# Expert 0 takes the last two batches by one-hot products, four banks in the last stage, bias rows loaded by the sync engine

## The edit

- The rows that tokens of the last two batches (tiles 28 to 31) send to expert 0 go to a further part of the table. The load of expert 0's rows waits for the 56 transfers of tiles 0 to 27. TensorE adds the late rows from `xa` by products with one-hot matrices of 128x640, four of them, built by VectorE as the router finishes; the four columns beside the rows come from a second, small load, which waits for the last 8 transfers, as the load for expert 1 does.
- Expert 0's `down` products stand behind all its `up` products, and the transposes of expert 1 behind them.
- The last stage writes four banks of PSUM in turn; ScalarE normalises the next group ahead of the Gelus and modulates it one Gelu earlier; TensorE's transposes of the next group stand ahead of `up2` number 2; a copy and a memset of VectorE go.
- At the start the bias rows are split first, the sync engine waits for this and for their store, and loads them; some norm steps change place; the modulation rows of a batch are loaded one step earlier, ahead of the emptying of the table.

```diff
-SLOTS = EXPERTS * TOKENS
+LATE_ROWS = EXPERTS * TOKENS
+SLOTS = LATE_ROWS + TOKENS
+LATEG = len(GROUPS) - 2
+LATE = TPB * GROUPS[LATEG][0]
+UP_BANK = (2, 3, 1, 6)
...
+            sp.wait_ge(bias_ok, 1)
             sp.dma_start(wkvg[:, :], wkvg_d).then_inc(ld_kvg, 16)
...
+            sp.wait_ge(st_bias, 16)
+            sp.dma_start(bias3[:, :], bias3_d).then_inc(ld_bias, 16)
...
-                if live(key, 0) and key not in (0, 1):
-                    load_rows(s, j)
+                if live(key + 1, 0) and key != 0:
+                    load_rows(s + 1, j + 1)
...
-                sp.wait_ge(scattered[i], 64 * (BATCH // 4))
+                sp.wait_ge(scattered[i], 16 * TOPK * LATE // 4)
...
-                if e == 1:
+                if e == 0:
+                    sp.wait_ge(scattered_late, 16 * TOPK * (TILES - LATE))
+                    sp.dma_start(late_cols[:, :, :], slot_d[LATE_ROWS:LATE_ROWS + CAPACITY, C:PAY].rearrange("(t p) c -> p t c", p=P))\
+                      .then_inc(ld_const, 16)
...
-                if key == 0:
-                    act.wait_ge(st_bias, 16)
-                    act.dma_start(bias3[:, :], bias3_d).then_inc(ld_bias, 16)
...
+                if g != len(FFN) - 1:
+                    normalised(g + 1, 1 - q)
                 for k in range(HB):
                     act.wait_ge(up2_mm, 4 * g + k + 1)
-                    act.activation(hid2[:, q, k, 0:n], ps[:, 2 + k % 2, 0:n], ACT.Gelu,
+                    act.activation(hid2[:, q, k, 0:n], ps[:, UP_BANK[k], 0:n], ACT.Gelu,
                                    bias=vec[:, V_FB1 + k:V_FB1 + k + 1]).then_inc(gelu2_ok, 1)
-                    if k == 0 and g != len(FFN) - 1:
-                        normalised(g + 1, 1 - q)
...
-                    if k == 2 and g != len(FFN) - 1:
+                    if k == 1 and g != len(FFN) - 1:
                         modulated(g + 1, 1 - q)
...
+            def late_rows(g):
+                first = TPB * (g - LATEG)
...
+                dve.tensor_tensor(late_row[:, :], slot_of[:, 0:TPB, 0, 0], slot_of[:, 0:TPB, 1, 0], ALU.add).then_inc(hot_step, 1)
+                dve.wait_ge(hot_step, (TPB + 1) * (g - LATEG) + 2)
+                for t in range(TPB):
+                    dve.tensor_scalar(late_hots[:, first + t, :], late_iota, late_row[:, t:t + 1], xa[:, LATE + first + t, R2:R2 + 1],
+                                      ALU.is_equal, ALU.mult).then_inc(hot_step, 1)
...
-            transpose_slots(0, 0)
+            def first_slots():
+                pe.wait_ge(slot_ok, len(GROUPS))
+                for i, (a, b) in enumerate(PARTS):
+                    for t in range(LATE, TILES):
+                        pe.wait_ge(hot_step, 1 + (TPB + 1) * ((t - LATE) // TPB + 1))
+                        pe.matmul(ps[:, i, 0:b - a], xa[:, t, 0:C], late_hots[:, t - LATE, a:b], start=(t == LATE), stop=False)
+                for t in range(ST):
+                    pe.wait_ge(xs_ok, t + 1)
+                    i, at = (0, P * t) if P * t < SPLIT else (1, P * t - SPLIT)
+                    ins = pe.matmul(ps[:, i, at:at + P], xs[0][:, t, 0:C], ident, start=False, stop=t in (SPLIT // P - 1, ST - 1))
...
-                    if e not in (0, EXPERTS - 1):
+                    if e not in (0, 1, EXPERTS - 1):
                         down(e - 1, 1 - q, k)
-                    if k == HB - 2 and e != EXPERTS - 1:
+                    if k == HB - 2 and e not in (0, EXPERTS - 1):
                         transpose_slots(e + 1, 1 - q)
+                if e == 0:
+                    for t in range(ST):
+                        down(0, 0, t)
+                    transpose_slots(1, 1)
...
             def up2(g, q, k):
-                wait(pe, gelu2_ok, 4 * g + k - 1)
+                wait(pe, gelu2_ok, 4 * (g - 1) + k + 1)
-                pe.matmul(ps[:, 2 + k % 2, 0:n], f1[:, P * k:P * k + P], hT[:, q, 0:n], start=True, stop=True).then_inc(up2_mm, 1)
+                pe.matmul(ps[:, UP_BANK[k], 0:n], f1[:, P * k:P * k + P], hT[:, q, 0:n], start=True, stop=True).then_inc(up2_mm, 1)
```

More of the change, by code:

```diff
@@ L34 @@
 GROUPS = tuple((b, 2) for b in range(0, BATCH - 2, 2)) + ((BATCH - 2, 1), (BATCH - 1, 1))
+LATEG = len(GROUPS) - 2
+LATE = TPB * GROUPS[LATEG][0]
+LATE_STEPS = 1 + (TPB + 1) * (len(GROUPS) - LATEG)
 ENDS = {b + n - 1: g for g, (b, n) in enumerate(GROUPS)}
@@ L98, in adaln_moe @@
 def adaln_moe(nc, x_d, c_d, wmod_d, wkvg_d, wq_d, wo_d, wr_d, w1_d, w2_d, f1_d, f2_d,
-              vec_d, b2_d, bias_d, const_d, head_d, empty_d, out_d):
+              vec_d, b2_d, bias_d, const_d, head_d, late_d, empty_d, out_d):
     mod_d = nc.dram_tensor("mod_rows", [BATCH, 6 * C], F32).ap()
@@ L209, in adaln_moe @@
         slot_id = sb("slot_id", [P, 2, ST])
+        late_cols = sb("late_cols", [P, ST, PAY - C])
+        late_row = sb("late_row", [P, TPB])
         slot_far = sb("slot_far", [P, ST])
@@ L223, in adaln_moe @@
         early = sb("early", [P, 1])
-        spare = sb("spare", [P, 2])
         xh2 = sb("xh2", [P, SUPT, C])
-        modc = sb("modc", [P, 2, 2, 2])
         hT = sb("hT", [P, 2, SUPT * P])
@@ L240, in adaln_moe @@
             sem(n) for n in ("setup_pool", "tanh_c", "silu_ok", "siluT_mm", "siluT_ok", "mod_mm", "mod_ok"))
-        modT_mm, modT_ok, bias_ok, stat_ok, rstd_ok, nmr_ok, setup_dve = (
-            sem(n) for n in ("modT_mm", "modT_ok", "bias_ok", "stat_ok", "rstd_ok", "nmr_ok", "setup_dve"))
+        modT_mm, modT_ok, bias_ok, stat_ok, rstd_ok, nmr_ok = (
+            sem(n) for n in ("modT_mm", "modT_ok", "bias_ok", "stat_ok", "rstd_ok", "nmr_ok"))
         mod_step, ln_step, bias_step, stat_n = (sem(n) for n in ("mod_step", "ln_step", "bias_step", "stat_n"))
@@ L261, in adaln_moe @@
         added_late = sems("added_late")
-        last_step, head_mm, head_step = sem("last_step"), sem("head_mm"), sem("head_step")
+        hot_step, head_mm, head_step = sem("hot_step"), sem("head_mm"), sem("head_step")
         zero_ok, x_plus, ysum_ok = sem("zero_ok"), sem("x_plus"), sem("ysum_ok")
         ld_ac, st_out = sems("ld_ac"), sems("st_out")
-        (ga_step, ys_gated, stat2_ok, mv2_ok, var2_ok, rstd2_ok, xh2_ok, modc_ok, x2_tr, hT_ok, up2_mm, gelu2_ok, down2_mm,
+        (ga_step, ys_gated, stat2_ok, mv2_ok, var2_ok, rstd2_ok, xh2_ok, x2_tr, hT_ok, up2_mm, gelu2_ok, down2_mm,
          y2_ok, y2_gated, res_ok) = (
-            sem(n) for n in ("ga_step", "ys_gated", "stat2_ok", "mv2_ok", "var2_ok", "rstd2_ok", "xh2_ok", "modc_ok", "x2_tr",
+            sem(n) for n in ("ga_step", "ys_gated", "stat2_ok", "mv2_ok", "var2_ok", "rstd2_ok", "xh2_ok", "x2_tr",
                              "hT_ok", "up2_mm", "gelu2_ok", "down2_mm", "y2_ok", "y2_gated", "res_ok"))
@@ L272, in adaln_moe @@
         scattered = sems("scattered", 4)
+        scattered_late = sem("scattered_late")
         block = ctx.enter_context(nc.Block())
@@ L309, in adaln_moe @@
         hot_rows = xa[:, :, :].rearrange("p t c -> p (t c)")[:, 0:ST * HEADT * P].rearrange("p (s n) -> p s n", s=ST)
+        late_iota = hid[:, 0, HB - 1, :]
+        late_hots = hid[:, 1, :, :]
         def head_ps(g):
@@ L395, in step @@
                 if key == 3:
-                    empty_slots(range(6, EXPERTS))
+                    empty_slots(range(6, EXPERTS + 1))
                     load_w1(0, 0)
@@ L407, in step @@
                     sp.dma_start(b2_rows[:, :, :], b2_d.unsqueeze(0).to_broadcast([P, EXPERTS + 1, C])).then_inc(ld_gains, 16)
+                    sp.dma_start(late_iota, late_d.to_broadcast([P, CAPACITY])).then_inc(ld_gains, 16)
                     sp.dma_start(f1[:, :], f1_d).then_inc(ld_ffn, 16)
@@ L475, in scatter @@
                     slot_d[:, :], bass.IndirectOffsetOnAxis(row_u[:, t, k:k + 1], 0), xa[:, t, :], None,
-                    bounds_check=SLOTS - 1, oob_is_err=False).then_inc(scattered[t % 4], 16)
+                    bounds_check=SLOTS - 1, oob_is_err=False).then_inc(scattered[t % 4] if t < LATE else scattered_late, 16)
             ready = []
@@ L493, in step @@
                 if key == 5:
-                    pool.wait_ge(st_empty, 16 * EXPERTS)
+                    pool.wait_ge(st_empty, 16 * (EXPERTS + 1))
                 if s - 4 in ENDS:
@@ L672, in modulated @@
                 act.wait_ge(x2_tr, g + 1)
-                act.wait_ge(modc_ok, g + 1)
+                first = batches(g).start
                 wait(act, up2_mm, 4 * (g - 1))
@@ L676, in modulated @@
                     act.activation(hT[:, q, SEQ * i:SEQ * i + SEQ], ps[:, 0, SEQ * i:SEQ * i + SEQ], ACT.Identity,
-                                   scale=modc[:, q, i, 1:2], bias=modc[:, q, i, 0:1]).then_inc(hT_ok, 1)
+                                   scale=modT[:, first + i, 1:2], bias=modT[:, first + i, 0:1]).then_inc(hT_ok, 1)
             def store(g, q):
@@ L734, in norm_bias @@
                                          op0=ALU.mult, op1=ALU.mult).then_inc(nmr_ok, 1)
[L736 to L742, removed]
```

(79 more changed lines are left out.)

3 lines of the change are left out of this document (removed).

## What the kernel has to compute

```python
def moe(x, router_W, router_b, W1, b1, W2, b2):      # inside the attention block
    probs = softmax(xf @ router_W + router_b)         # xf: (4096, 128), E = 8
    topk_probs, topk_idx = top_k(probs, 2)
    topk_probs = topk_probs / topk_probs.sum(-1)
    for eid in range(E):
        mask = (topk_idx == eid).reshape(-1)
        idx = nonzero(mask, size=CAPACITY)             # CAPACITY = 640, in order of tokens
        tok, choice = idx // 2, idx % 2
        h = gelu(xf[tok] @ W1[eid] + b1[eid]) @ W2[eid] + b2[eid]     # 128 -> 512 -> 128
        out = out.at[tok].add(gate[:, None] * h)
...
h = layernorm(x) * (1 + ca) + sa
x = x + ga * attention_and_moe(h)
h = layernorm(x) * (1 + cb) + sb
x = x + gb * (gelu(h @ w1 + b1) @ w2 + b2)            # the last stage, 128 -> 512 -> 128
```

## Where the time went without the edit

| what | us |
|---|---|
| median of 3 runs | 332.83 (332.47 to 333.76) |
| profiled execution, its own time | 332.04 |
| its span | 330.0 |
| PE busy | 279.1 (85%) |
| DVE busy | 229.7 (70%) |
| ACT busy | 174.0 (53%) |
| POOL busy | 155.2 (47%) |
| chain that ended last: PE / DVE / issue / DMA / POOL | 53% / 21% / 10% / 6% / 5% |

### Profiler output for the unedited kernel

The page is one execution under the profiler, slowest core; times in us unless marked ns, Lnnn a source line. Parts: engine busy times, 40 slices in busy tenths (PEclk is TensorE's granted clock), DMA queues, the critical chain, the costliest instruction groups (busy, mean ns, idle before and its releaser), DMA issues.

```text
span 330.0 us, 5978 instructions
## 1 busy us (share of the span) xinstructions
PE 279.1 (85%) x1705; PEld 206.7 (63%) x1705; DVE 229.7 (70%) x839; ACT 174.0 (53%) x521; POOL 155.2 (47%) x166
## 2 busy tenths in 40 slices
PE   2499999898999999963029999999999798999994
PEld 1066666566666666642017888888879576677684
DVE  4679999999998989754034456556775899754543
ACT  2457777677778777523005343443330567666551
POOL 3220117775778585857710145665575534431000
PEclk9999999999999999985558999999999999999999
DMA  6969955333334311101142044443203342321112
GB/s 191 302 168 216 267 143 189 110 118 113 116 128 130 138 61 34 43 34 51 49 146 63 19 138 145 146 133 116 85 24 110 118 145 89 118 67 32 32 35 64
DMA packets 41815, 36.52 MB, mean 111 GB/s; under 512 B 3699, under 2 KB 37383, under 8 KB 41783
## 3 DMA queue, kind: packets, MB, share of 16 engines
q1 hardware_dynamic: 33936, 27.47, 29.0%
q0 software_dynamic: 3328, 6.54, 5.9%
q10 hardware_dynamic: 4518, 2.13, 2.2%
HBM read 20.55 MB, written 15.99 MB: 111 GB/s over the span
## 4 chain that ended last, share of the span: by engine, by line
PE 53%; DVE 21%; issue 10%; DMA 6%; POOL 5%; ACT 3%; SPq 1%; DVEq 0%; POOLq 0%; ACTq 0%
PE ps L1323 11%; PE ps L1335 10%; PE ps L1394 8%; PE ps L1386 6%; PE ps L1171 3%; POOL slots L474 3%; DMA rows<-mod_rows 2%; PE ps L1301 2%; DVE gnum L907 2%; PE ps L1239 2%; DVE qab L929 2%; DVE topi L814 2%; PE ps L1165 1%; PE ps L1311 1%; DMA wmod<-in_wmod 1%
## 5 line engine op out<-in xcount | busy, mean ns | idle before, releaser
L474 POOL DMA_INDIRECT slots<-xa,row_u x64 | 65.3, 1020 | 38.3 <-DVE row_u L842 22.9
L538 POOL DMA_INDIRECT pairs<-ys,slot_tok x40 | 41.8, 1045 | 49.3 <-issue 30.5
L657 ACT ACTIVATE hid<-ps,bcol 128x384 f32<-128x384 f32 x64 | 30.3, 523 | 59.5 <-PE ps L1323 59.1
L1335 PEld LDWEIGHTS ps<-w,hid 128*128 128x128 f32 x320 | 39.7, 192 | 2.3 <-issue 1.0
L1323 PE MATMUL ps<-xeT,w 128*128 128x256 f32 (+1 forms) x128 | 40.8, 450 | 0.4 <-DVE xeT L984 0.4
L1335 PE MATMUL ps<-w,hid 128*128 128x128 f32 x320 | 40.0, 275 | 0.7 <-issue 0.7
L1394 PEld LDWEIGHTS ps<-f,hid 128*128 128x128 f32 x256 | 31.7, 191 | 8.4 <-ACT hid L690 5.0
L1386 PE MATMUL ps<-hT,f 128*128 128x256 f32 (+1 forms) x88 | 34.5, 486 | 2.8 <-ACT hT L676 2.5
L690 ACT ACTIVATE hid<-ps,vec 128x256 f32<-128x256 f32 (+1 forms) x44 | 24.6, 568 | 21.3 <-PE ps L1386 21.1
L1394 PE MATMUL ps<-f,hid 128*128 128x128 f32 x256 | 33.4, 277 | 1.0 <-ACT hid L690 0.9
L1323 PEld LDWEIGHTS ps<-xeT,w 128*128 128x128 f32 x128 | 23.4, 200 | 10.3 <-issue 1.9
(11 more groups left out here) (162 smaller groups left out, 608.7 us busy)
## 6 DMA issues: line engine op xcount, KB each, us to landing
w<-in_w SPq DMA_DIRECT2D x16, 256.0 KB, 4.3
pairs<-res SPq DMA_DIRECT2D x8, 512.0 KB, 4.1
slots<-empty SPq DMA_DIRECT2D x8, 330.0 KB, 7.3
xs<-slots SPq DMA_DIRECT2D x8, 330.0 KB, 3.9
ac<-pairs SPq DMA_DIRECT2D x5, 512.0 KB, 4.2
rows<-mod_rows SPq DMA_DIRECT2D x14, 128.0 KB, 3.4
x<-in_x SPq DMA_DIRECT2D x3, 512.0 KB, 7.5
ac<-pairs SPq DMA_DIRECT2D x6, 256.0 KB, 2.9
```

Source lines behind the costliest of these rows:

```text
L474: pool.indirect_dma_start(slot_d[:, :], bass.IndirectOffsetOnAxis(row_u[:, t, k:k + 1], 0), xa[:, t, :], None, bounds_check=SLOTS - 1, oob ...
L538: pool.indirect_dma_start(pair_d[:, :], bass.IndirectOffsetOnAxis(slot_tok[q][:, t:t + 1], 0), ys[q][:, t, :], None, bounds_check=TOPK * T ...
L657: act.activation(hid[:, q, k, a:b], ps[:, 2 + 2 * (k % 2) + i, 0:b - a], ACT.Gelu, bias=bcol[:, q, k:k + 1]).then_inc(gelu_ok, 1)
L1335: ins = pe.matmul(ps[:, 6 + i, at:at + P], hid[:, q, k, P * t:P * t + P], w2[:, q, k, :], start=(k == 0), stop=(k == HB - 1))
```

## A guess before measuring

Between attention and experts GpSimd's scatter queue was taken as the bound, with TensorE idle from about 155. The sum 332.8 - 8 - 1 - 1 = 322.8 became 323.3 us with a little for new stalls, range 319.0 to 327.5.

## On the chip

The kernel now needs 2.5% less time.

| what | before | changed |
|---|---|---|
| median, us | 332.65 (332.37 to 333.76, 4 runs) | 324.44 (323.99 to 325.26, 4 runs) |
| ratio, 95% interval | | 0.9748 [0.9721, 0.9775] |
| profiled execution, its own time / span | 332.04 / 330.0 | 325.26 / 323.3 |
| PE busy | 279.1 (85%) | 287.0 (89%) |

The changed kernel is 8.2 us faster. In a second series on another chip it took 323.91 us against 332.82, ratio 0.9731 [0.9703, 0.9758].

The account below looks back on a forecast made before the run.

Parts of the forecast that it names:

- 8 us from expert 0 no longer waiting for the last eight transfers: Between attention and experts: expert 0's load starts earlier, and expert 1's earlier start plus `down` blocks gives 3.5 + 4.45, about 8 us.
- 1 us from the start: Start: ScalarE no longer waits until 11.98 for the bias rows' store, modulation rows pass the table's emptying; 1 us.
- 1 us from the last stage: Last stage: TensorE idles 4.2 us of 44 in 256 to 300; four banks give about 1 us.
- where 1.8 was forecast: Expert 0's first `up` starts near 163.3, against the last transfer's start at 165.10.
- 178.54 us as the start of expert 1's first `up` block: Kernel before: expert 1's first `up` at 178.54, five `down` blocks (4.45 us) still owed; 175.0 forecast after the change.
- 175.0 - 165.1 = 9.9 us: Changed kernel: expert 1's first `up` starts near 175.0; the last transfer had started at 165.10.
- where 7.4 was forecast: Expert 1's rows land near 172.5, their load standing behind two small ones; last transfer starts at 165.10.
- called the two loads ahead of it small: Before expert 1's first `up`: its load stands behind two small ones, so its rows land near 172.5.
- counted the half clock before as work off the path: Between attention and experts: the slow clock, 0.82 in 172 to 184, falls on work then off the path.
- feared that the sync engine, standing still for the store of the bias rows, would give back what ScalarE won: Start: the sync engine stands still for the bias rows' store, counted against the gain; 1 us taken for the start.
- later TensorE is full, so four banks give about 1 us: Last stage: the path goes through VectorE for much of it, later TensorE is full; four banks give about 1 us.
- The way to slower that the prediction named: Half clock through expert 0's products, expert 1 no earlier, blocked sync queue delaying start 3 us: about 335.5 us; slower, chance 0.02.

Follow-up runs that it names:

- the old middle: Changed kernel with the one-hot products, separate late rows and new order of expert 0 put back as before: 330.70 us, ratio 0.9937.
- the kernel with the fillers: Changed kernel plus three products of 256 columns nobody reads, one after expert 0's down products, two after expert 1's transposes: 324.26 us, ratio 0.9742.

## Looking back

### Why the prediction was right, and where it was wrong

The prediction said 323.3 us with a range of 319.0 to 327.5, against 324.44 measured. Its sum had three terms: 8 us from expert 0 no longer waiting for the last eight transfers, 1 us from the start, 1 us from the last stage. The total was off by 1.1 us; of the terms the first was too large, the second too small, and the third had, by the traces, the wrong sign. That the total came so close is in part luck: errors of opposite sign met, in the sum and inside its first term.

**The main cause was right.** Before, TensorE had nothing to do while GpSimd wrote the last rows of the table and the first load followed. Now expert 0 takes the rows of the last two batches by products with one-hot matrices and its load waits for the earlier transfers alone, so its `up` and `down` products, from 161.36 to 171.30, end before expert 1's rows are there. Against the last transfer they stand where the prediction put them: the first `up` product starts 1.9 us ahead of it, where 1.8 was forecast. With this part alone taken out of the changed kernel it took 330.70 us against 324.44: 6.3 us of the 8.2 by the ratios. In the traces the stretch from GpSimd's last transfer to the last expert fell from 83.83 to 77.90 us, 5.9 us; without this part it took 82.53 in the one execution traced, so the traces give it 4.6 to 5.9.

**Why 5.9 and not 8.** Three steps can be named, in the trace's frame of the last transfer.
- The prediction took 178.54 us as the start of expert 1's first `up` block in the kernel before. That row of the chain holds eight instructions, two blocks, and the first of them was still expert 0's fourth; expert 1's began at 178.54 + 1.08 = 179.62. This hid 1.08 us of gain.
- Expert 1's first product came later than forecast. The first `up` was to start 175.0 - 165.1 = 9.9 us after the last transfer and started 174.33 - 163.25 = 11.08 after it, 1.2 us more. Of this 0.9 is the landing of its rows, 8.3 us after the last transfer where 7.4 was forecast: the load took 4.94 us, where expert 0's had taken 3.13 in the kernel before. The prediction called the two loads ahead of it small, but only one is (10 KB); the other has 384 KB, more than the 330 KB of the rows, and stood behind this load before. No run put it back there, so its share is not shown. The other 0.3 lie on VectorE, which now adds expert 0's late columns first.
- The clock fell again. The prediction counted the half clock before as work off the path; but TensorE then waited for expert 1's rows (0.80 us) and for VectorE (1.21 us), the granted clock went from 1.00 to 0.50 at about 174.7, and the first three blocks took 5.16 us instead of 3.24, 1.92 more.

8.0 + 1.1 - 1.2 - 1.9 gives 6.0, what the trace shows. The clock's part is not time that could simply be won back, though: two executions in which it stayed at full speed there (3.47 us for these blocks), one with three more products in the wait and one with the old start, took 76.66 and 78.12 us from the last transfer to the last expert, and four at half clock took 77.23 to 77.90. By its times the kernel with the three more products took 324.26 us, as without them.

The Trainium skill, "TensorE: Matmul & The Clock Gate", under "What's actually happening", says of this clock that "the default state is throttled, and activity releases the throttle"; the trace agrees, with 0.50 granted in 150 to 153, where TensorE was busy for 1.30 of 3.00 us, and 1.00 from about 157.7, while the one-hot products ran without a gap.

**The start was worth more than 1 us.** The prediction feared that the sync engine, standing still for the store of the bias rows, would give back what ScalarE won. It stood still for 2.2 us (4.98 to 7.18), and no wait came of it in the trace: the store of the modulation rows was issued at 13.90, before at 14.00. The store of the bias rows, issued 1.7 us earlier, had landed 3.5 us after its issue, where it had taken 6.0. VectorE reached the third batch at 22.09 instead of 25.07. With only the start put back the kernel took 327.23 us, 2.8 more by the medians. Of the 3.0 us, 1.85 were left at GpSimd's last transfer. With the new start and the old middle it was 2.76 (162.34 against 165.10), and in a second execution of the changed kernel 2.25 (162.85). So the rest is in part the spread between executions, and in part, as far as single executions can say, what the one-hot products add to the attention stage. Which of the start's edits carries the gain was not separated.

**The last stage gave no 1 us; by the traces it cost 1.5.** The step that failed is "later TensorE is full, so four banks give about 1 us". Beside it stood that the path there goes through VectorE, and the times fit that: the transposes of group 4, the first group of four tiles, came 25.8 us after the last expert, and 25.7 with the whole last stage put back, so the change shortens nothing ahead of them. But TensorE now waits 2.12 us in one piece there, where it waited 0.28, and the granted clock falls to half behind it; this wait, of 2.06 to 2.13 us, stood in all six profiled executions with four banks, and in neither of the two with two banks. From there to VectorE's last operation the changed kernel took 53.6 us, and 52.10 with the stage put back. By the times the kernel with the stage put back is 0.8 us faster, not clear of noise. With only the order of the normalising and the transposes put back, four banks kept, it took 322.53 us against 323.91 on the same chip, and 52.83 us against 53.65 for this stretch: the order carries about half of the cost by the traces. The wait stayed, so the order did not open it; whether the banks did or another edit that goes with them (the earlier modulation, the dropped copy and memset, the places of the second product) was not separated.

The way to slower that the prediction named, half clock through all of expert 0, did not come: its four `up` blocks took 4.54 us, full speed. The clock had risen at about 157.7, in the one-hot products, which ran from 153.03 to 159.9. Without them, with the middle put back, it stood at 0.50 until about 172.5, and the first three blocks of expert 0 took 4.79 us instead of 3.24.

### What to carry to other kernels

When a stage waits for the last pieces of a table, look for a consumer that can take the last pieces from where they lie, by a product with a one-hot matrix, and give it a place in the idle time; then ask at once what the next consumer waits for, for it is still bound by the last piece, and the gain ends there. Look at the size of every load that the new order puts ahead of that piece. More buffers do not shorten a chain that another engine sets; here the stage that got them shows one long wait in place of short ones, and the slow clock followed it. And count the instructions in a merged row of the chain before using its start as a milestone.

### What the runs showed of the hardware

The granted clock falls in some executions and not in others, also of one kernel. After two waits for expert 1, the second of 1.21 us, it went to 0.50 where the first had been 0.46 to 0.80 us (four executions, 5.16 us for three blocks) and stayed at 1.00 where it had been 0.38 (the old start, 3.47 us). At the start it was at half for a part of the first 22 us in one execution of the changed kernel and not at all in another:

```profile
0.00:22.00 22.00, 12.94 (x33) 6.76 (x34) 15.95 (x73) 8.80 (x27) 7.45 (x18) 0.84 0.75 209
```

```profile
0.00:22.00 22.00, 13.21 (x35) 7.08 (x35) 16.01 (x74) 9.21 (x28) 7.45 (x18) 1.00 0.77 215
```

The kernel is the same in both. So single executions of one kernel differ by such falls (322.88 to 325.88 us within six runs of the kernel with the fillers), and a difference of 1 us wants the stage boundaries of several traces beside the times.

GpSimd writes its transfers one in 1.28 us (0.97 and an issue of 0.30), and the last of them lands 2.3 to 2.4 us after its start in both kernels. The Trainium skill, "DMA: Bandwidth & Descriptors", section "Anatomy of one DMA — SWDGE (gpsimd) path", puts the fixed part of one transfer at about 2.0 us; the trace's 2.34 and 2.36, in which the moving of the rows is contained, agree with that.
